# A recurrence of 112 steps: ScalarE's loop written out, and one matmul pair for y1 instead of two

### What is the reference?

```python
def _newton_schulz(G):
    X = G.T / (jnp.linalg.norm(G) + 1e-07)
    A = X @ X.T
    Bm = b * A + c * (A @ A)
    return (a * X + Bm @ X).T

def step(carry, inp):
    S, m = carry
    xi, ki, qi, di = inp
    eps = di / (1.0 + di * jnp.sum(ki * ki, axis=-1, keepdims=True))
    err = jnp.einsum('bdn,bn->bd', S, ki) - xi
    grad = (eps * err)[..., None] * ki[:, None, :]
    m = BETA * m + grad
    S = S - ALPHA * jax.vmap(_newton_schulz)(m)
    y = jnp.einsum('bdn,bn->bd', S, qi)
    return ((S, m), y)
```

### What does the change do?

ScalarE's `Fori` over four turns of 14 pairs of steps becomes a Python loop over 56 pairs, with the square root's table called for once. For y1, the product of k with (n2 times a unit matrix plus gram) is replaced by the product of k with gram alone, by one matmul pair; the reduction that follows multiplies it by gram_n = n2 times a unit matrix plus gram, which a new VectorE operation makes, where it multiplied by gram. ScalarE's eye_bn is gone.

```diff
@@ TensorE
-                    pe.wait_ge(ebn_ready, t + 1)
+                    pe.wait_ge(trace_ready, t + 1)
                     pe.wait_ge(kbd_ready, t + 1)
-                    mm(y1_bank[:, WIDE:2 * WIDE], flat_k, eye_bn_w[:, :], start=True, stop=False)
                     pe.wait_ge(gram_ready, t + 1)
-                    mm(y1_bank[:, WIDE:2 * WIDE], flat_k, gram_w[:, :], start=False, stop=True).then_inc(y1_ready, 1)
+                    mm(y1_bank[:, WIDE:2 * WIDE], flat_k, gram_w[:, :], start=True, stop=True).then_inc(y1_ready, 1)
@@ VectorE
                 v.scalar_tensor_tensor(m_t[par][:, 2:4, :], spread_banks[:, 2:4, 0:P], now[par][:, F_COL], m_t[1 - par][:, 2:4, :],
                                        ALU.mult, ALU.add).then_inc(mb_ready, 1)
+                dve.wait_ge(n2_ready, t + 1)
+                dve.wait_ge(gram_ready, t + 1)
+                v.scalar_tensor_tensor(gram_n[:, :], eye_bc[:, :], n2, gram[:, :], ALU.mult, ALU.add).then_inc(gn_ready, 1)
                 dve.wait_ge(n5_ready, t + 1)
                 v.reciprocal(r5, n5).then_inc(r5_ready, 1)
                 if par == 1:
                     dve.wait_ge(eps_ready, i + 2)
                     invert(1, t + 2 * PAIR)
                 dve.wait_ge(y1_ready, t + 1)
-                dve.wait_ge(gram_ready, t + 1)
+                dve.wait_ge(gn_ready, t + 1)
                 dve.wait_ge(ka4_ready, t + 1)
-                v.tensor_tensor_reduce(junk[:, :], y1_bank[:, WIDE:WIDE + N], gram[:, :], NS_C, ka4,
+                v.tensor_tensor_reduce(junk[:, :], y1_bank[:, WIDE:WIDE + N], gram_n[:, :], NS_C, ka4,
                                        ALU.mult, ALU.add, y2_col).then_inc(y2_ready, 1)
@@ ScalarE
                 a(n2, root, ACT.Square, bias=rec_t[:, F_TINY]).then_inc(n2_ready, 1)
-                act.wait_ge(n2_ready, t + 1)
-                a(eye_bn[:, :], eye_bc[:, :], ACT.Copy, scale=n2).then_inc(ebn_ready, 1)
@@ ScalarE
             move_eps(0)
-            with act.Fori(0, L // PAIR // TURN) as turn:
-
-                a(dummy, cols[:, 16:17], ACT.Sqrt)
-                for u in range(TURN):
-                    i = turn * TURN + u
-                    step(0, i * PAIR, i)
-                    finish(i * PAIR)
-                    step(1, i * PAIR + 1, i)
-                    finish(i * PAIR + 1)
+            a(dummy, cols[:, 16:17], ACT.Sqrt)
+            for i in range(L // PAIR):
+                step(0, i * PAIR, i)
+                finish(i * PAIR)
+                step(1, i * PAIR + 1, i)
+                finish(i * PAIR + 1)
             copy_s(L)
```

More of the change, by code:

```diff
@@ L27 @@
 ARENA = 21504
-TURN = 14
 UNROLL = 4
@@ L149, in decoder_kernel @@
         phase = sb("phase", [P, 4])
-        gram_w, u_eye_w, eye_bn_w, nrm_w = (sb(n, [P, WIDE]) for n in ("gram_w", "u_eye_w", "eye_bn_w", "nrm_w"))
-        gram, u_eye, eye_bn, nrm = gram_w[:, 0:N], u_eye_w[:, 0:N], eye_bn_w[:, 0:N], nrm_w[:, 0:1]
+        gram_w, u_eye_w, nrm_w = (sb(n, [P, WIDE]) for n in ("gram_w", "u_eye_w", "nrm_w"))
+        gram, u_eye, nrm = gram_w[:, 0:N], u_eye_w[:, 0:N], nrm_w[:, 0:1]
+        gram_n = sb("gram_n", [P, N])
         gram_u = sb("gram_u", [P, N])
@@ L299, in decoder_kernel @@
         trace_ready, root_ready, n2_ready = sem("trace_ready"), sem("root_ready"), sem("n2_ready")
-        ebn_ready, ka4_ready = sem("ebn_ready"), sem("ka4_ready")
+        gn_ready, ka4_ready = sem("gn_ready"), sem("ka4_ready")
         rowu_ready, gramu_ready, gram_ready, bd_ready = (
@@ L863, in _ @@
             v.memset(s_b[:, :, :], 0.0).then_inc(zeroed, 1)
-            for buf in (u_eye_w, eye_bn_w, nrm_w):
+            for buf in (u_eye_w, nrm_w):
                 v.memset(buf[:, :], 0.0)
```

### Where does the old version spend its time?

The page is one execution under the profiler, slowest core; times in us unless marked ns, Lnnn a source line. Parts: engine busy times, 40 slices in busy tenths (PEclk is TensorE's granted clock), DMA queues, the critical chain, the costliest instruction groups (busy, mean ns, idle before and its releaser), DMA issues.

```text
span 1135.8 us, 28150 instructions
## 1 busy us (share of the span) xinstructions
PE 1028.9 (91%) x9058; PEld 718.6 (63%) x9058; DVE 721.9 (64%) x2303; ACT 503.5 (44%) x1500; POOL 453.7 (40%) x1655
## 2 busy tenths in 40 slices
PE   5689999989999899999899999899999998898992
PEld 2237776767777677777677676566666666665551
DVE  6388788767888668888578884456665555522224
ACT  1073556555556546556456552144444445311221
POOL 0003666656666556667466663011111112021113
PEclk9799999978999979999699999999999999799997
DMA  5005100000000000000000000600000003310112
GB/s 138 1 0 154 46 0 0 0 1 0 0 0 0 1 0 0 0 0 0 1 0 0 0 0 1 242 1 22 21 20 20 20 0 142 137 42 28 42 37 79
DMA packets 15921, 34.08 MB, mean 30 GB/s; under 512 B 6944, under 2 KB 10912, under 8 KB 14688
## 3 DMA queue, kind: packets, MB, share of 16 engines
q1 hardware_dynamic: 13760, 28.04, 7.5%
q0 software_dynamic: 2112, 5.51, 1.6%
HBM read 29.87 MB, written 5.51 MB: 31 GB/s over the span
## 4 chain that ended last, share of the span: by engine, by line
PE 75%; ACT 13%; issue 5%; DVE 4%; DMA 2%; POOL 1%; POOLq 0%; SPq 0%; DVEq 0%; ACTq 0%
PE spread_banks L622 8%; PE bank L516 5%; PE spread_banks L556 4%; PE bank L577 4%; PE bank L606 4%; PE bank L594 4%; PE bank L565 4%; PE spread_banks L521 3%; PE bank L548 3%; ACT eye_bn_w L1333 3%; PE spread_banks L793 3%; ACT cols L1331 3%; ACT cols L1327 2%; PE bank L579 2%; PE bank L506 2%
## 5 line engine op out<-in xcount | busy, mean ns | idle before, releaser
L1088 DVE TENSOR_REDUCE arena<-spread_banks 112x1 f32<-112x375 f32 x128 | 70.0, 547 | 79.2 <-PE spread_banks L622 78.5
L1547 POOL TENSOR_TENSOR arena<-tables,small 128x448 f32<-128x448 f32 x32 | 29.8, 934 | 218.5 <-PE spread_banks L622 177.2
L622 PE MATMUL spread_banks<-tables,arena 128*112 128x375 f32 x256 | 104.6, 492 | 9.3 <-ACT arena L1377 7.1
L1342 ACT ACTIVATE q_now<-q_one,cols 128x16 f32<-128x16 f32 x112 | 34.4, 307 | 159.4 <-DVE q_one L1025 159.4
L1377 ACT ACTIVATE arena<-spread_banks,arena 112x375 f32<-112x375 f32 x128 | 73.2, 579 | 61.0 <-DVE arena L1088 60.8
L516 PE MATMUL bank<-m_b,p_bd 128*128 128x128 f32 (+1 forms) x338 | 95.4, 366 | 1.1 <-POOL p_bd L1528 1.1
L516 PE MATMUL bank<-outer,p_bd 128*128 128x128 f32 x336 | 91.8, 356 | 0.0
L1528 POOL TENSOR_TENSOR p_bd<-q_now,mask_b 128x128 f32<-128x128 f32 x112 | 45.6, 407 | 96.4 <-ACT q_now L1342 95.0
L1315 ACT COPY s_b<-bank 128x512 f32<-128x512 f32 x113 | 66.1, 585 | 7.1 <-PE bank L516 7.1
L1479 POOL COPY now<-tables 128x53 f32 (+1 forms) x113 | 26.1, 231 | 101.3 <-DVE tables L965 96.3
L577 PE MATMUL bank<-eye_bn_w,k_bd 128*128 128x64 f32 x224 | 49.6, 305 | 16.9 <-ACT eye_bn_w L1333 16.9
(11 more groups left out here) (278 smaller groups left out, 2693.3 us busy)
## 6 DMA issues: line engine op xcount, KB each, us to landing
tables<-in_w_r SPq DMA_DIRECT2D x8, 1536.0 KB, 11.0
arena<-in_ctx_t SPq DMA_DIRECT2D x8, 375.0 KB, 3.2
rows_dram<-in_c_zero SPq DMA_DIRECT2D x1, 1792.0 KB, 8.2
arena<-rows_dram POOLq DMA_DIRECT2D x14, 128.0 KB, 2.4
out_dram<-w_out POOLq DMA_DIRECT2D x14, 128.0 KB, 2.0
arena<-in_w_shared SPq DMA_DIRECT2D x1, 1536.0 KB, 6.4
mask_i<-in_mask SPq DMA_DIRECT2D x8, 187.5 KB, 3.6
arena<-in_xt SPq DMA_DIRECT2D x1, 896.0 KB, 5.3
```

The source lines that it names most:

```text
L622: mm(bank[hh % 3][0:L, 0:S2], q_bd[g % 2][:, h, :], k_t[par][:, g, :], start=True, stop=True).then_inc(sc_ready, 1)
L1088: v.tensor_reduce(row_max[g % 2][0:L, h:h + 1], bank[hh % 3][0:L, 0:S2], AX.X, ALU.max, negate=True).then_inc(max_ready, 1)
```

### How fast was the old version?

| | before |
|---|---|
| time, median of 3 runs | 1137.62 us (1126.78 to 1139.84) |
| time of the profiled execution | 1137.37 us |
| its span | 1135.8 us |
| TensorE busy | 1028.9 us (91%) |
| VectorE busy | 721.9 us (64%) |
| ScalarE busy | 503.5 us (44%) |
| GpSimd busy | 453.7 us (40%) |
| TensorE's share of the chain that ended last | 75% |
| granted clock, 230 to 236 us | 1.00 |
| granted clock, 245 to 260 us | 0.50 |
| granted clock, 265 to 305 us | 1.00 |

### What was expected?

The prediction took TensorE's order of work and the small operations between its matmuls to bound the 112-step recurrence. Savings of 25 us (ScalarE's loop ends) and 22 us (y1) sum to 47 us: 1137.6 becomes 1090 us, range 1077 to 1112.

### Faster or slower?

Run time went down by 4.9%.

| | before | after |
|---|---|---|
| time, median | 1138.73 us (1126.78 to 1140.35, 4 runs) | 1080.01 us (1078.89 to 1080.52, 4 runs) |
| time of the profiled execution | 1137.37 us | 1080.06 us |
| its span | 1135.8 us | 1078.5 us |
| ScalarE busy | 503.5 us | 473.8 us |
| VectorE busy | 721.9 us | 717.1 us |

The kernel is 5.0% faster: the ratio is 0.9505, with a 95% interval of 0.9439 to 0.957. The time is also steadier: four runs of after lie within 1.6 us, those of before within 13.6 us.

The account below looks back on a forecast made before the run.

Parts of the forecast that it names:

- The loop: forecast 25 us: ScalarE's stream in the 112-step recurrence: written out, it runs straight without pauses at three wraps, removing about 25 us.
- the price of a wrap: ScalarE's loop in the recurrence: each of three wraps costs 8.5 us, the pause plus following steps at lower granted clock.
- The stream fetched in time: ScalarE's written-out stream in the recurrence: as straight as the 28 steps inside a turn, which show no pause.
- the danger named: ScalarE's written-out stream fetched too slowly: eleven pauses of 8.5 us, about 1184 us; slower by over 2% given 0.03.
- y1: forecast 22 us: y1 in each recurrence step: a single pair needing gram ends sooner, mean 0.2 us a step, 22 us for 112.
- The gain where all of it arrives: Even steps, lacking the last reciprocal ahead of y2: the whole 0.35 us from the earlier y1 was expected.
- Odd steps: Odd recurrence steps: the new VectorE operation ahead of the y2 reduction moves w_bd by 0.15 us, leaving only 0.1 us.

### Why was the prediction right, and where its terms were off?

**The main cause.** Two changes each gave half. ScalarE's loop cost about 10 us at each of its three wraps: with the loop written out alone the kernel took 1107.1 us instead of 1138.1. The other half is a shorter step: with y1 from one pair as well, it took 1080.0 us, and the recurrence fell from 556.5 to 525.2 us. The forecast was 1090 us (1077 to 1112) from a sum of 47 us; 58.7 were measured. The direction held, and each term gained by what it had named, but both were sized too small, and in the second one step of the reasoning was wrong.

**The loop: forecast 25 us, measured 31.** The step that failed is the price of a wrap. I took the mean of the three intervals between the four table loads, 147.9 us, and from it 28 steps, which gave 8.5 us. But the first interval begins at the first step of the recurrence, with no low clock from an earlier wrap in it, and its loads are 143.8 us apart (99.31 to 243.07); the two full turns took 150.1 and 150.0 us. The run without the loop gives 9.7 us a wrap in the recurrence. With TensorE kept busy with constants through the wraps, the kernel took 1121.2 us, and its profiled execution splits the 9.7: 3.3 us are ScalarE's pause and table load, and 6.4 us are the steps of 7.6 us at a granted clock of 0.50 that come after TensorE has stood still for 3.3 us. The Trainium skill ("TensorE: Matmul & The Clock Gate", "Why this matters for your kernels") advises against gaps between bursts of matmuls because the clock drops after them. These traces agree on the fall, from 1.00 to 0.50, and here it cost twice the gap of 3.3 us. It also came after gaps as short as 0.98 us.

**The stream fetched in time: right.** The written-out stream was to be as smooth as the 28 steps inside a turn, and the danger named was pauses of its own. None came: in the kernel after, the recurrence ran at a granted clock of 1.00 in every window, and from 150 to 600 us no engine waited for more than 1.2 us at a time.

**y1: forecast 22 us, measured 27** (1107.1 to 1080.0 us; 31 in the recurrence). The old y1 was two matmul pairs, one of them waiting for eye_bn, ScalarE's tile of n2 times the unit matrix; the new one is a single pair. Two things in this step were off in opposite directions, and a rounding came on top: the mean of 0.35 and 0.1 us is 0.225, which makes 25 us for 112 steps, where 0.2 made 22. That the term came out near what was measured is partly luck.
- The gain where all of it arrives was put at 0.35 us a step and is 0.26. I let the single pair start 0.04 us behind gram; it starts 0.14 us behind, on the chain.
- Odd steps were to keep only 0.1 us, since the new VectorE operation would push w_bd back by 0.15 us. They gained as much as the even ones: 4.72 us against 4.98. This is the step that failed. The delay was added to the time at which w_bd used to end, as if the y2 reduction ahead of it didn't move. But the reduction had started 0.05 us behind y1, and an earlier y1 let it start earlier. In the kernel after it does wait for VectorE, 0.22 us behind y1, and w_bd still ends 4.54 us into the step instead of 4.71, 0.18 us before it is needed (0.27 before).

What made the step shorter is that two pairs no longer stand behind the last operand. Both operands of the old y1 came late, and the two pairs ran one behind the other after the later one, eye_bn. With the wait for eye_bn kept and one pair only, the kernel took 1090.2 us, and its recurrence, 534.4 us, was 22.1 us shorter than with two pairs; that leaves 9.2 us for the wait and ScalarE's operation. With the wait gone and an extra pair of zeros that ran before gram was there, the kernel took 1076.9 us, and the recurrence was as short as with one pair (524.7 against 525.2 us). So the second pair costs its time only where it stands behind a late operand.

**The two parts may help each other; the times don't show it.** With y1 changed and the loop kept, the kernel took 1120.7 us, 17 less than before by the medians and 11 to 30 by the interval, and anything from 1113 to 1143. Written out, the loop let the same change bring 27 us, which that interval includes. The one profiled execution points to a loss at the wraps: the low clock lasted about 34, 20 and 27 us after them instead of 20 each, and a wrap cost 12.9 us instead of 9.7. The forecast simply added two terms, each taken at full clock, and didn't ask whether a shorter step changes what a wrap costs.

**What went back.** The recurrence gained 60.3 us, the span 57.3: 2.4 us more were spent behind it, and it began 0.6 us later. Why is open; the stretch behind it took between 448.9 and 452.9 us in kernels that don't differ there.

### What carries over to other kernels?

A short pause on an engine that isn't the bottleneck can cost three times its length, when TensorE stands still in it and the granted clock falls: look at the stretch behind each wrap, not only at the wrap. When a loop's price is taken from the distance between its heads, leave out the first turn, which no wrap precedes. Count a matmul by what stands ahead of it: one that waits for the last operand costs its full time, one that can run during the wait costs nothing.

### What did the runs show of the hardware that was not expected?

ScalarE paused for 2.2 to 2.5 us at a wrap with a body of 28 steps, and not at all with a body of 8. The table load isn't the reason: it takes 1.28 us in both and comes after the pause. Instruction transfers fit the difference. The DMA view of the kernel before, for the 4 us around the first wrap (240 to 244 us), has two of them, one within the pause (241.5 us) and one 0.6 us behind its end, during the table load (243.6 us); the kernel with the loop of 8 steps has none from 150 to 350 us.

```profile
GB/s 0 0 0 0 0 0 0 0 0 0 0 0 0 0 0 82 0 0 0 0 0 0 0 0 0 0 0 0 0 0 0 0 0 0 0 0 82 0 0 0
...
q14 instruction: 2, 0.02, 1.1%
```

Over the recurrence the kernel before has 23 of them, the one with the loop written out 14, and the one with the loop of 8 steps 2. That a long body is fetched anew at each turn, and a short one kept, is argued from this and not shown. The Trainium skill ("ScalarE: Activation LUTs", "What ACT_TABLE_LOAD costs") gives 1283 ns for the load, as these rows do, and adds a drain of about 1380 ns for a switch to another set; at these loads, which name the set already in use, no drain shows: in the loop of eight steps the next instruction starts 1.30 us after the load does.

Nor did the same standing still always bring the same fall. The clock fell after TensorE had stood still for 1.73 and for 1.33 us, and not after 1.54 us in the same execution; with waits of 0.98 us it fell after some and not after others. Runs with wraps are also the less even ones, probably for this reason: 1113 to 1143 us and 1162 to 1194 us with them, against 1106.4 to 1107.8, 1078.9 to 1080.5 and, with the wait for eye_bn kept, 1086.2 to 1091.1 us without.
